# Turning the short attention's probabilities by block transfers and VectorE, and one stationary tile for the state's two parts

## What was changed

23 of the 32 quarters of the short attention, the odd ones from 5 to 49, no longer pass through TensorE for their transposition. ScalarE writes the exponentials of such a quarter into `apart`, sorted by the block of 32 keys within 128; 16 transfers from SBUF to SBUF on the SyncE queue move the blocks between partition groups; and VectorE turns the 32x32 blocks with one transpose instruction for each unit. The product with the values of such a quarter comes three quarters later instead of one, so the order of `weigh` changes, long and short outputs are accumulated in separate places of `out_ps`, and VectorE takes them half by half in four steps. ScalarE evicts both of the units that VectorE shared in the quarter ahead of a moved one.

For the recurrence the state's high part (64 columns) and low part (64 columns) stand side by side in one stationary tile `st_hl`, so one product with the gates' high weights gives both in 128 rows; the low weights see only the high part. That makes four products instead of six per gate part and step, and VectorE adds the two halves of 64 rows.

The rings for keys and turned probabilities become smaller, that of the values is by column blocks, and the queries come in five parts instead of three.

```diff
-Q_PARTS = [(0, 2), (2, 9), (9, 16)]
+Q_PARTS = [(0, 2), (2, 4), (4, 8), (8, 12), (12, 16)]
-K_RING, P_RING, T_RING = 3, 6, 8
+K_RING, P_RING, T_RING, V_RING = 2, 6, 4, 9
+MOVED = range(5, 50, 2)
+def outputs_late(n):
+    return n in MOVED or n - 3 in MOVED and n - 1 in MOVED
+WEIGHED_IN = {n: n + (3 if n in MOVED else 1) for n in range(QUARTERS)}
+HALVES = [n for n in WEIGHED if n % 2]
+TAKEN_IN = {n: WEIGHED_IN[n] + outputs_late(WEIGHED_IN[n]) for n in HALVES}
+        turned_by_act = lambda u: u % 2 == 0 or u // 4 + 1 in MOVED
+        BLOCKS_IN = 16 * 16

 # SyncE
+            def move(n):
+                sp.wait_ge(normed, 4 * (n + 1))
+                if n != MOVED[0]:
+                    sp.wait_ge(block_turned, 4 * MOVED.index(n))
+                for a in range(4):
+                    for r in range(4):
+                        sp.dma_start(blocks[32 * r:32 * r + 32, a, :, :, :], apart_of(n)[32 * a:32 * a + 32, r, :, :, :]).then_inc(blocks_in, 16)
+            for n in MOVED:
+                if n > 5 and n % 4 == 1:
+                    load_x(n // 4 + 2)
...
+                move(n)

 # GpSimd, normalise
+                at = apart_of(n)[:, :, u % 4, :, :].rearrange("p r c j -> p r (c j)") if n in MOVED else probs[:, u % P_RING, :]
+                pool.tensor_scalar(at, at, inverse[:, u % 8:u % 8 + 1], share, ALU.mult, ALU.mult).then_inc(normed, 1)

 # ScalarE, exponent
+                if n in MOVED:
+                    src = src.rearrange("p (c r j) -> p c r j", c=TC, r=4)
+                    dst = apart_of(n)[:, :, u % 4, :, :].rearrange("p r c j -> p c r j")
+                    if MOVED.index(n) >= 2:
+                        act.wait_ge(blocks_in, BLOCKS_IN * (MOVED.index(n) - 1))

 # VectorE
+            def add_gates(src, cols, rows, at):
+                n = cols.stop - cols.start
+                dve.tensor_tensor(gates[:, cols], src[0:NQ, 0:n], rows, ALU.add).then_inc(half_added, 1)
+                dve.wait_ge(half_added, at + 1)
+                return dve.tensor_tensor(gates[:, cols], src[NQ:P, 0:n], gates[:, cols], ALU.add)
+            def take_outputs(n):
+                b, half, at = n // 4, half_of(n), TAKEN_AT[n]
+                dve.wait_ge(weighed, WEIGHED_AT[n] + 1)
...
+                dve.tensor_copy(both[:, :, :], out_ps[:, half, 0, :, :]).then_inc(out_step, 1)
...
+                dve.tensor_tensor(both[:, :, :], out_ps[:, half, 1, :, :], both[:, :, :], ALU.add).then_inc(out_step, 1)
...
+                dve.tensor_scalar(own[:, :], both[:, 0, :], mask[:, 0:1], None, ALU.mult).then_inc(out_step, 1)
...
+                dve.scalar_tensor_tensor(ot[:, half, :], both[:, 1, :], mask[:, 1:2], own[:, :], ALU.mult, ALU.add).then_inc(out_taken, 1)
+            def turn_blocks(n, j):
+                i = MOVED.index(n)
+                dve.wait_ge(blocks_in, BLOCKS_IN * (i + 1))
+                if i:
+                    dve.wait_ge(weighed, WEIGHED_AT[MOVED[i - 1]] + 1)
+                src = blocks[:, :, j, :, :].rearrange("p a c j -> p c a j")
+                dve.transpose(turned_moved[:, j, :, :].rearrange("p c (a i) -> p c a i", a=4), src).then_inc(block_turned, 1)
 # VectorE's order in quarter n, without what stays
                 find_least(4 * n)
                 find_least(4 * n + 1)
+                if n - 3 in MOVED:
+                    turn_blocks(n - 3, 2)
+                    if not outputs_late(n):
+                        turn_blocks(n - 3, 3)
...
+                find_least(4 * n + 3)
                 for task in FIRST[n]:
                     take(task)
                 invert(4 * n + 2)
+                    if n - 2 in MOVED:
+                        turn_blocks(n - 2, 0)
+                    if n - 3 in MOVED and outputs_late(n):
+                        turn_blocks(n - 3, 3)
...
+                if n - 2 in MOVED:
+                    turn_blocks(n - 2, 1)

 # TensorE
+            def state_products(dst, cols, close=True):
+                pe.matmul(dst, st_hl[:, 0, :], uc_h[:, 0, cols], start=True, stop=False)
+                for k in range(KC):
+                    pe.matmul(dst[0:NQ], st_h[:, k, :], uc_l[:, k, cols], start=False, stop=False)
+                return close_products(dst, cols) if close else None
+            def close_products(dst, cols):
+                return pe.matmul(dst, st_hl[:, 1, :], uc_h[:, 1, cols], start=False, stop=True)
 # weigh
-                        last = pe.matmul(out_ps[rows, b % 2, half, :, :].rearrange("p h q -> p (h q)"), vals[b % 2][:, c, att, cols],
-                                         turned[:, (4 * n + j) % T_RING, c, :], start=(att == 0 and c == 0), stop=(att == 1 and c == TC - 1))
+                        last = pe.matmul(out_ps[rows, half, att, :, :].rearrange("p h q -> p (h q)"), vals[:, (TC * b + c) % V_RING, att, cols],
+                                         turned_of(n, j)[:, c, :], start=c == 0, stop=c == TC - 1)
```

More of the change, by code:

```diff
@@ L26 @@
 BIG = 3.0e38
[L29 removed]
+Q_PARTS = [(0, 2), (2, 4), (4, 8), (8, 12), (12, 16)]
+Q_RING = 8
+PART_IN = {4: 1, 10: 2, 26: 3, 42: 4}
 WARM_UPS = 16
@@ L54, in plan @@
     second[0] = [("v", (0, 2)), ("v", (0, 3))]
-    second[4] += [("q", (1, 0)), ("q", (1, 1))]
-    second[22] += [("q", (2, 0)), ("q", (2, 1))]
+    for n, part in PART_IN.items():
+        second[n] += [("q", (part, 0)), ("q", (part, 1))]
     for n in range(1, QUARTERS - 1):
         first[n].append(("k", n + 1))
[L59 to L64, removed]
+    for b in range(1, B):
+        for c in range(TC):
+            n = 4 * b - (2 if b > 1 else 3) + c
+            if n % 4 == 1 and n >= 5:
+                first[n].insert(0, ("v", (b, c)))
+            elif outputs_late(n):
+                first[n].append(("v", (b, c)))
+            else:
+                second[n].append(("v", (b, c)))
+    for g in range(len(GROUPS) - 4):
+        at = 8 * g + 12
         a, b = GROUPS[g]
@@ L74, in plan @@
         second[at + 8] += [("st", b)]
+    second[52] += [("wo", 5)]
+    second[53] += [("xt", 5)]
+    second[54] += [("xf", 5), ("xg", 5)]
+    second[55] += [("cf", 10), ("cg", 10)]
+    second[56] += [("st", 10), ("xo", 5)]
+    second[57] += [("cf", 11), ("cg", 11)]
+    second[58] += [("st", 11)]
     second[57] += [("wo", 6)]
@@ L89 @@
 LAST = QUARTERS + 2
+BY_PE = [n for n in range(QUARTERS) if n not in MOVED]
+PE_TURNED = {4 * n + j: 4 * i + j for i, n in enumerate(BY_PE) for j in range(4)}
+WEIGHED_IN = {n: n + (3 if n in MOVED else 1) for n in range(QUARTERS)}
+WEIGHED = sorted(range(QUARTERS), key=lambda n: (WEIGHED_IN[n], n))
+WEIGHED_AT = {n: i for i, n in enumerate(WEIGHED)}
+HALVES = [n for n in WEIGHED if n % 2]
+TAKEN_AT = {n: i for i, n in enumerate(HALVES)}
+TAKEN_IN = {n: WEIGHED_IN[n] + outputs_late(WEIGHED_IN[n]) for n in HALVES}
 TASKS, BANKS, BEFORE, AFTER = [], {}, {}, {}
@@ L96, in place_tasks @@
     for n in range(-1, LAST):
-        if 1 <= n <= QUARTERS:
+        if 1 <= n <= QUARTERS and n - 1 not in MOVED:
             order += [("turn", 4 * n - 2), ("turn", 4 * n - 1)]
         order += FIRST[n]
-        if 0 <= n < QUARTERS:
+        if n in BY_PE:
             order += [("turn", 4 * n), ("turn", 4 * n + 1)]
@@ L212, in build, with slot_free @@
         rows_of = lambda n: NQ * len(GROUPS[n])
+        apart_of = lambda n: apart[MOVED.index(n) % 2]
+        turned_of = lambda n, j: turned_moved[:, j] if n in MOVED else turned[:, j]
+        turned_by_act = lambda u: u % 2 == 0 or u // 4 + 1 in MOVED
+        BLOCKS_IN = 16 * 16
+        def slot_free(eng, u):
+            was = u - P_RING
+            if was in PE_TURNED:
+                eng.wait_ge(turn_full, PE_TURNED[was] + 1)
+            elif was >= 0:
+                eng.wait_ge(exp_done, was + 1)
         def emptied_after(eng, task):
@@ L265, in _ @@
                 sp.dma_start(x1[0:NQ, n, :], x_own[at:at + NQ]).then_inc(own_in, 16)
-            for b in range(3, B):
+            load_x(3)
+            load_queries(2)
+            for n in MOVED:
+                if n > 5 and n % 4 == 1:
+                    load_x(n // 4 + 2)
+                if n in (13, 29):
+                    load_queries(3 if n == 13 else 4)
+                move(n)
+            for b in range(MOVED[-1] // 4 + 3, B):
                 load_x(b)
-                if b == 3:
-                    load_queries(2)
             for g in range(len(GROUPS)):
@@ L326, in _ @@
                 b, quarter = n // 4, n % 4
-                if b and quarter == 1:
-                    split_outputs(b - 1)
+                for done in range(B):
+                    if n == TAKEN_IN[4 * done + 3] + 1:
+                        split_outputs(done)
                 for kind, arg in SECOND[n - 1]:
@@ L337, in _ @@
                 if quarter == 2 and b + 1 < B:
-                    for part in (1, 2):
+                    for part in range(1, len(Q_PARTS)):
                         if b + 1 == Q_PARTS[part][0]:
@@ L434, in _ @@
             for n in range(LAST - 1):
```

(83 more changed lines are left out.)

103 lines of the change are left out of this document (54 added, 49 removed).

## The computation

```python
# x: (16, 512, 256); 16 heads of 16; all float32
q, ks, vs, kl, vl = heads(x @ Wq), *heads(x @ Wkv_short), *heads(x @ Wkv_long)
bias  = -abs(i - j) * (1 - decay_factor)
short = softmax(q ks^T / 4 + bias) @ vs
long  = softmax(q kl^T / 4) @ vl
a     = sigmoid(mix_weight)
x1    = layernorm(x + (a * short + (1 - a) * long) @ Wo)
c     = in_c                       # (512, 256): one state row per position
for xt in x1:                      # 16 steps, over the first axis
    f, i = sigmoid(xt @ wf.T + c @ uf.T + bf), sigmoid(xt @ wi.T + c @ ui.T + bi)
    c = f * c + i * tanh(xt @ wc.T + c @ uc.T + bc)
out = layernorm(x1 + tanh(x1 @ wo.T + c @ uo.T + bo))
```

## Where the time went without the edit

| | |
|---|---|
| time, median of 3 (lowest to highest) | 584.55 us (584.13 to 584.85) |
| the profiled execution: time, span of its slowest core | 584.21 us, 582.3 us |
| mean granted TensorE clock of that core | 0.975 of full speed |
| TensorE busy, share of the span, matmuls | 549.7 us, 94%, 4884 |
| VectorE | 431.4 us, 74% |
| ScalarE | 327.9 us, 56% |
| GpSimd | 299.6 us, 51% |
| chain that ended last, TensorE's share | 80% |

### Profiler output for the unedited kernel

The page is one execution under the profiler, slowest core; times in us unless marked ns, Lnnn a source line. Parts: engine busy times, 40 slices in busy tenths (PEclk is TensorE's granted clock), DMA queues, the critical chain, the costliest instruction groups (busy, mean ns, idle before and its releaser), DMA issues.

```text
span 582.3 us, 13206 instructions; the slowest of 8 cores (578.1 to 582.3 us)
## 1 busy us (share of the span) xinstructions
PE 549.7 (94%) x4884; PEld 393.3 (68%) x4884; DVE 431.4 (74%) x1094; ACT 327.9 (56%) x806; POOL 299.6 (51%) x425
## 2 busy tenths in 40 slices
PE   8999989999999999999999999999999999998960
PEld 7666656777766777767767776767767776775640
DVE  2886878777786858778787778778787778778555
ACT  3566656566554746655566556655566556645314
POOL 1665564755555454645555454645555454533204
PEclk9999989999999999999999999999999999999785
DMA  6910420010101001010101001010101000000002
GB/s 164 256 47 1 103 75 2 1 38 1 38 1 39 1 3 37 1 37 2 37 1 38 2 4 35 2 37 1 38 2 38 1 1 2 2 1 1 2 2 72
DMA packets 11150, 16.97 MB, mean 29 GB/s; under 512 B 1296, under 2 KB 5968, under 8 KB 11088
## 3 DMA queue, kind: packets, MB, share of 16 engines
q1 hardware_dynamic: 10544, 15.73, 9.9%
q10 hardware_dynamic: 544, 0.39, 0.3%
HBM read 15.08 MB, written 1.05 MB: 28 GB/s over the span
## 4 chain that ended last, share of the span: by engine, by line
PE 80%; DVE 9%; ACT 5%; issue 2%; DMA 1%; POOL 1%; SPq 1%; ACTq 0%; POOLq 0%; DVEq 0%
PE work L716 35%; PE work L812 20%; PE out_ps L829 10%; PE scores_ps L803 10%; ACT probs L412 3%; PE scores_ps L836 2%; DMA x_in<-in_xT 1%; PE scores_ps L716 1%; DVE least L591 1%; DVE vals L501 1%; DVE turned L599 1%; DVE probs L588 1%; ACT turned L417 1%; PE work L767 1%; PE work L724 1%
## 5 line engine op out<-in xcount | busy, mean ns | idle before, releaser
L300 POOL TENSOR_SCALAR probs<-probs,inverse,small 128x512 f32<-128x512 f32 x256 | 202.2, 795 | 219.9 <-DVE inverse L595 219.0
L417 ACT ACTIVATE turned<-work 128x512 f32<-128x512 f32 x128 | 76.4, 597 | 194.6 <-PE work L812 194.2
L812 PEld LDWEIGHTS work<-ident_sb,probs 128*128 128x128 f32 x1024 | 110.0, 142 | 70.8 <-issue 67.1
L812 PE MATMUL work<-ident_sb,probs 128*128 128x128 f32 x1024 | 147.3, 283 | 3.3 <-POOL probs L300 2.0
L599 DVE COPY turned<-work 128x512 f32<-128x512 f32 x128 | 87.5, 684 | 28.8 <-PE work L812 27.9
L412 ACT ACTIVATE probs<-probs,least 128x512 f32<-128x512 f32 x128 | 91.1, 713 | 3.2 <-DVE least L588 3.1
L588 DVE CUSTOM_DVE_ANT_0 probs<-scores_ps,dist_sb 128x512 f32<-128x512 f32 x128 | 85.6, 687 | 9.3 <-PE scores_ps L803 8.7
L412 ACT ACTIVATE probs<-scores_ps,least 128x512 f32<-128x512 f32 x128 | 87.0, 684 | 5.3 <-DVE least L591 5.3
L591 DVE TENSOR_REDUCE least<-scores_ps 128x1 f32<-128x512 f32 x128 | 83.7, 676 | 8.5 <-PE scores_ps L803 8.5
L803 PE MATMUL scores_ps<-keys,q_pairs 32*128 32x512 f32 x512 | 73.2, 642 | 0.7 <-ACT keys L393 0.7
L829 PE MATMUL out_ps<-turned,vals 128*32 128x128 f32 x2048 | 70.0, 278 | 3.4 <-DVE turned L599 3.3
(11 more groups left out here) (150 smaller groups left out, 716.8 us busy)
## 6 DMA issues: line engine op xcount, KB each, us to landing
x_in<-in_xT SPq DMA_DIRECT2D x16, 512.0 KB, 3.9
xq_in<-in_xq SPq DMA_DIRECT2D x2, 448.0 KB, 8.9
x<-in_x_own SPq DMA_DIRECT2D x1, 896.0 KB, 6.1
out<-xo SPq DMA_DIRECT2D x7, 128.0 KB, 2.1
x<-in_uc SPq DMA_DIRECT2D x1, 768.0 KB, 10.1
xo<-in_wx SPq DMA_DIRECT2D x1, 768.0 KB, 12.7
raw<-in_wk SPq DMA_DIRECT2D x2, 256.0 KB, 5.6
raw<-in_wv SPq DMA_DIRECT2D x1, 512.0 KB, 6.4
```

The source lines that it names most:

```text
L300: pool.tensor_scalar(probs[:, u % P_RING, :], probs[:, u % P_RING, :], inverse[:, u % 8:u % 8 + 1], share, ALU.mult, ALU.mult).then_inc(no ...
L417: act.activation(turned[:, u % T_RING, :, :].rearrange("p c n -> p (c n)"), bank_of(("turn", u)), ACT.Copy).then_inc(emptied[BANKS["turn", ...
L812: last = pe.transpose(dst[:, P * c:P * c + P], probs[:, u % P_RING, P * c:P * c + P], ident_sb[:, :])
```

## On the chip

The edit cost 28.5% of the run time.

The changed kernel takes 753.6 us (746.7 to 766.2, four runs) where the kernel before took 584.7 us beside it: a ratio of 1.285, 95% interval 1.276 to 1.294. It is 169 us slower; 548 us was forecast, and all cores agree (spans of 739 to 753 us in the profiled execution). In some executions, here the one of 766.2 us, one die runs at a lower granted clock and takes longer; the medians in this text keep them and the ratios leave them out.

The account below looks back on a forecast made before the run. TensorE was taken to bound the kernel; 42 us of turns and 11 us of state products gave 531.5 us without new waits. Expecting only 30 us plus 6 us, it forecast 548 us, range 532 to 572.

Parts of the forecast that it names:

- The transfer's duration: Block transfers on SyncE's queue: 16 issues at 0.37 us and 2.1 us of landing make 8 us.
- The landing: End of the block transfers: 2.1 us, taken from the output stores in the profile before.
- The other half of the loop: From a moved quarter's first block turn on VectorE to its last: 7.5 us.
- The loop itself: Transfers of 8 us and turns of 7.5 us through one block buffer: 15.5 us for two quarters.
- strongest way to end slower: Transfers take 13 us, not 8, by queued issues: loop 20.5 us, kernel 672 us; chance of slower 0.11.
- two times of 14.7 and 15.5 us: Per two quarters, TensorE's need and the transfer loop; 15.4 us was taken where it was 16.7, giving 30 us.
- VectorE's load: 92 evictions become 92 equally long transposes, plus about 0.8 us: 13.6 us of work per two quarters.
- The turns taken from TensorE: 23 moved quarters lose four turns each, 92 of 256, at 0.455 us: 42 us off TensorE's queue.
- The state's products: Recurrence gates lose two of six products per part; 15 steps give 11 us.

## Looking back

### Why the prediction was wrong

**The main cause.** The probabilities of a moved quarter pass through one block buffer, and the next moved quarter's 16 transfers may start only when VectorE has turned the last block of the one before. That loop took 23.25 us for every two quarters where the kernel before had needed 16.5, 22 times: 148 of the 169 us. It has two halves, 11.9 us of transfers and 11.4 us on the engines. Both are shown: with two buffers and every transfer left in, the kernel fell from 753.6 to 660.2 us; with half the transfers, to 656.6 us; with the outputs taken early in VectorE's queue, right behind a quarter's first row minima, to 684.2 us; with two buffers and the early outputs together, to 620.1 us.

**What bounds the kernel.** The prediction said that TensorE bounds the kernel, and that only what shortens or stalls its queue counts. That held of the kernel before (busy 198.90 of 200 us). In the changed kernel it is the loop that sets the time: 408 fewer matmuls are recorded, TensorE is busy 74% of the span, and the chain that ended last has 28% of the span in SyncE's issues.

**The transfer's duration: the step that failed first.** The prediction took 0.37 us for an issue, from a load of 512 KB in the trace before, and made 16 x 0.37 + 2.1 = 8 us. Measured, by the median: 0.59 us for an issue and 0.04 us to the next. Sixteen took 10.0 to 11.3 us, 10.5 on average, and the last one landed 1.4 us later, 11.9 us in all. The load was one that SyncE issued alone. Another load of the same size in the trace before, right behind two smaller ones, took 0.58 us:

```profile
67.96 0.58 SPq L224 DMA_DIRECT2D x_in<-in_xT  x1
```

The landing was right: 2.1 us was taken, and 2.0 us from issue to landing was measured. The Trainium skill, "DMA: Bandwidth & Descriptors", section "Anatomy of one DMA", puts the fixed part of a transfer that GpSimd issues at about 2.0 us; here, from SyncE, 64 KB took 2.0 us, near it. That section's table lists about 50 ns for the sequencer's dispatch, on GpSimd's path too; an issue from SyncE held its queue 590 ns here, and for SyncE the measurement decides. The bytes hardly matter: with a quarter of them the kernel took 746.4 us.

**The other half of the loop: the second failed step, and the larger lesson.** The prediction set 7.5 us from the first block's turn to the last, without a row for it. It was 10.6 us on average, and 11.4 us to the next issue, since the stop is passed round. VectorE, waiting for the landing, takes no outputs; TensorE stops before the product that needs their place (76 us of such waits from 100 to 480 us); and when it goes on, its clock has fallen. In one round, in the stretch from 344.7 to 348.5 us, behind 4.34 us without a matmul and two short turns, the granted clock was 0.53 of full speed, near 1.2 of 2.4 GHz, and the product and the scores took 1.94 and 1.93 us, where the same took 1.08 and 1.14 us at full clock in the kernel before. (The Trainium skill, "TensorE: Matmul & The Clock Gate", "The HAM clock gate": an idle array falls back to 1.2 GHz; the trace agrees, with 0.53.) Those late scores hold up the last two block transposes. With the outputs taken early, the time from the first block transpose to the next issue fell from 11.4 to 8.3 us; how much of that the clock gave back, and how much the wait itself, was not told apart.

The same product and scores in the kernel before:

```profile
300.96 1.08 PE L829 MATMUL out_ps<-turned,vals 128*32 128x128 f32 x32
305.00 1.14 PE L803 MATMUL scores_ps<-keys,q_pairs 32*128 32x512 f32 x8
```

The stretch in the changed kernel and the one behind it, as the profile gives them (busy us of PE, PEld, DVE, ACT, POOL; clock; DMA share; GB/s):

```profile
344.70:348.50 3.80, 3.72 (x40) 2.03 (x40) 0.86 (x2) 0.01 (x1) 0.17 (x1) 0.53 0.09 30
348.50:352.70 4.20, 4.07 (x24) 3.00 (x21) 4.09 (x10) 3.36 (x10) 1.64 (x3) 1.00 0.00 0
```

**The loop itself was seen and priced too low.** The prediction named it, at 8 + 7.5 = 15.5 us for two quarters, and each half came out 3.9 us longer: 11.9 + 11.4 = 23.3 us. Its strongest way to end slower had transfers of 13 us and a loop of 20.5 us, 672 us; that was the mechanism of the first half, and it left the second at 7.5 us. A forecast that found two times of 14.7 and 15.5 us, took 15.4 for its sum, and had made the larger of a price read off another transfer, should not have given the slower side only 0.11.

**VectorE's load.** A block transpose was put at the eviction's 684 ns and took 702 ns: right. VectorE's load did not become the bound: leaving out 46 of the 92 transposes in the kernel with two buffers and early outputs (620.1 us), 32 us of work, gave 12 us.

**The turns taken from TensorE, 42 us.** They did leave its queue, but none of it showed in the time. Even with the two waits taken away, by two buffers and early outputs, the kernel took 620.1 us, 36 us more than before, with TensorE idle 96 of 618 us where it had been idle 33 of 582. In an order of work fitted to TensorE at 94% busy, the turns of a moved quarter were also what TensorE did while probabilities were made; without them it waits for row minima, evictions and the scaled probabilities in pieces of one to three microseconds. That last reading is argued from the waits; no run shows it alone. Where the 36 us lie can be read from the ends of GpSimd's scaling: 18 us between quarter 5's and quarter 49's (381.5 us against 363.9 before), 15 us from there to quarter 63's, where no further quarter is moved (134.9 against 119.5 us), and the rest at the ends. In the kernels without a moved quarter the latter stretch took 130.1 us with the new plan of the values and 122.8 us with the old one, so part of these 15 us comes with that plan and not with the moves: in its last quarters nothing moves in any of the three. How much is open.

**The state's products, 11 us.** The tile that joins the state's two parts gave 3.4 us alone (580.9 against 584.3 us). TensorE's busy time fell by 9.6 us, near the sum, and part of that came back as idle time, 2.7 instead of 1.1 us in 200 us, while VectorE was busy 7.4 us more; that its second additions cause these waits was not tried.

**The rest of the change.** The prediction gave the new plan of the values and the smaller rings no term. With no quarter moved and all else changed the kernel took 626.1 us, 42 us more than before; with the values planned as before, 593.0 us. Room for the block buffers was made with smaller rings and values computed closer to their use, and in a kernel this full that has a price of its own.

### What to carry to other kernels

A new stage that returns through one buffer makes a loop: write down all of it, issue by issue, landing, each consumer in its place in its queue, and the release, and compare the sum with the time between two uses; within a tenth of each other is not safe. "Double-buffer for performance", says the Trainium skill ("Trainium Kernel Development and Optimization", "Best Practices"); the second block buffer was worth 93 us here. Price a transfer by the number of instructions that issue it, with the cost of one like it issued in a row, and expect a wait in an in-order queue to be handed to every engine that depends on work behind it.

### What the runs showed of the hardware

- A transfer from SBUF to SBUF of 32 rows took SyncE 0.59 us to issue (median; 0.51 at the least, 1.9 at the most) and 0.04 us to the next; a group of 16 took 10.5 us on average, with 64 KB as with 16 KB each. The load of 512 KB from HBM took 0.37 us on its own, and 0.58 us right behind such a group (340.94 us above) or behind two smaller loads (67.96 us above). Why, and whether a second engine's queue would share the issues, was not tried.
- The landing of such a transfer, 2.0 us from its issue, fell only to 1.8 us with a quarter of the bytes.
- VectorE's transpose of 128x512 in blocks of 32x32, with a permuted source in SBUF, took 702 ns (667 to 712), about an eviction of that size from PSUM (684 ns).
- After a stop of 4.3 us and two short turns TensorE's granted clock was 0.53 over 3.8 us and 1.00 over the 4.2 us behind them; over 200 us it was 0.81 with the stops and 0.94 with two buffers and early outputs.
